# Feed-forward of a local transformer: squares, log-exponent pairs and scalings placed between GELUs

### What is the reference?

```python
def ffn_layer(x, g, bln, W1, b1, W2, b2):
    mu = x.mean(-1, keepdims=True)
    var = ((x - mu) ** 2).mean(-1, keepdims=True)
    xn = (x - mu) / jnp.sqrt(var + 1e-05) * g + bln
    hg = xn @ W1 + b1
    a, gate = jnp.split(hg, 2, -1)
    return a * jax.nn.gelu(gate, approximate=False) @ W2 + b2
for i in range(DEPTH):          # 6
    x = attn_layer(shift_tokens(x), Wqkv[i], q_scale[i], k_scale[i], Wo[i]) + x
    x = ffn_layer(shift_tokens(x), ln_g[i], ln_b[i], W1[i], b1[i], W2[i], b2[i]) + x
```

### Which lines change?

On ScalarE the GELUs of group 1 are no longer one unbroken series: the square of group 2 goes behind the first GELU of group 0, the log-exponent pair of group 2 behind the first GELU of group 1, the square of group 3 behind the second, the scaling of group 2 behind the third. The table loads are written out where the function changes, and the pairs of groups 0 and 1 have none. On VectorE the centring of group 3 goes ahead of group 1's gated products, and the first of these ahead of the normalising of group 2. In the attention block the two matmuls that prime PSUM banks 4 and 5 with the mask are made in the first layer only.

```diff
-                        for r in range(2):
-                            mm = pe.matmul(PS[:, 4 + r, :], k.identb[:, :], MASKB[:, 0, :], start=True, stop=True)
-                        mm.then_inc(s.primed, 1)
+                        if layer == 0:
+                            for r in range(2):
+                                mm = pe.matmul(PS[:, 4 + r, :], k.identb[:, :], MASKB[:, 0, :], start=True, stop=True)
+                            mm.then_inc(s.primed, 1)
...
-                            else:
-                                act.wait_ge(s.primed, layer + 1)
+                            elif layer == 0:
+                                act.wait_ge(s.primed, 1)
...
                         def rstd(g):
-                            nc.scalar.preload_act_table_set(LNEXP)
                             act.wait_ge(s.var_in_psum, n0 + g + 1)
...
-                        square(0)
-                        rstd(0)
-                        scale_and_bias(0)
-                        square(1)
-                        rstd(1)
-                        scale_and_bias(1)
-                        square(2)
-                        gelu(0)
-                        rstd(2)
-                        square(3)
-                        scale_and_bias(2)
-                        gelu(1)
-                        rstd(3)
-                        scale_and_bias(3)
-                        gelu(2)
-                        gelu(3)
+                        for g in range(2):
+                            square(g)
+                            rstd(g)
+                            scale_and_bias(g)
+                        nc.scalar.preload_act_table_set(GELU)
+                        gelu(0, 0)
+                        square(2)
+                        for m in range(1, FM):
+                            gelu(0, m)
+                        gelu(1, 0)
+                        nc.scalar.preload_act_table_set(LNEXP)
+                        rstd(2)
+                        nc.scalar.preload_act_table_set(GELU)
+                        gelu(1, 1)
+                        square(3)
+                        gelu(1, 2)
+                        scale_and_bias(2)
+                        for m in range(3, FM):
+                            gelu(1, m)
+                        nc.scalar.preload_act_table_set(LNEXP)
+                        rstd(3)
+                        nc.scalar.preload_act_table_set(GELU)
+                        scale_and_bias(3)
+                        for g in range(2, NG):
                             for m in range(FM):
...
+                                gelu(g, m)
...
                         centre(2)
-                        gated(0)
+                        gated_from(0, 0)
+                        centre(3)
+                        gated(1, 0)
                         normalise(2)
-                        centre(3)
-                        gated(1)
+                        gated_from(1, 1)
                         normalise(3)
```

More of the change, by code:

```diff
@@ L28 @@
 LNEXP = "natural_log_exp_and_others"
+GELU = "gelu_and_others"
 class Names:
@@ L2193, in scale_and_bias @@
                             op.then_inc(s.affine, 1)
-                        def gelu(g):
-                            nc.scalar.preload_act_table_set("gelu_and_others")
-                            for m in range(FM):
[L2198 to L2203, removed]
@@ L2219, in _, with gelu @@
-                        gelu(2)
-                        gelu(3)
+                        def gelu(g, m):
+                            act.wait_ge(s.gate_in_psum, FM * (n0 + g) + m + 1)
+                            if m < FM - 1:
+                                act.activation(GL[:, m % 2, :], PS[:, 4 + 2 * (m % 2) + 1, :], ACT.Gelu, bias=b1g[:, m:m + 1]).then_inc(s.gelu, 1)
+                            else:
+                                r = slice(GATE_AT, GATE_AT + FL)
+                                act.activation(GL[0:FL, m % 2, :], PS[r, LAST, :], ACT.Gelu, bias=b1g[r, m:m + 1]).then_inc(s.gelu, 1)
@@ L2239, in normalise, with gated, copy_rest, gated_from @@
                             op.then_inc(s.xnormed, 1)
[L2241 to L2248, removed]
+                        def gated(g, m):
+                            r = rows(m)
+                            if m < FM - 1:
+                                dve.wait_ge(s.a_in_psum, (FM - 1) * (n0 + g) + m + 1)
+                            dve.wait_ge(s.gelu, FM * (n0 + g) + m + 1)
+                            dve.scalar_tensor_tensor(out=H[0:r, g % 2, m, :], in0=PS[0:r, 4 + 2 * (m % 2), :], scalar=b1a[0:r, m:m + 1],
+                                                     in1=GL[0:r, m % 2, :], op0=ALU.add, op1=ALU.mult).then_inc(s.h, 1)
+                        def copy_rest(g):
                             dve.wait_ge(s.h, FM * (n0 + g) + FM + 2)
                             dve.tensor_copy(H[GATE_AT:GATE_AT + last, g % 2, FM - 1, :], H[0:last, g % 2, FM - 1, :]).then_inc(s.rest, 1)
+                        def gated_from(g, m):
+                            for i in range(m, FM):
+                                gated(g, i)
+                            copy_rest(g)
                         def add_kept(g):
@@ L2283, in _ @@
                         add_ffn(0)
-                        gated(2)
+                        gated_from(2, 0)
                         add_ffn(1)
-                        gated(3)
+                        gated_from(3, 0)
                         add_ffn(2)
```

### What does the profiler show before the change?

How to read it: one execution, slowest core, us unless ns; L and a number is a source line. 1 busy time by engine, 2 the same in 40 slices (tenths; PEclk the granted TensorE clock), 3 DMA queues, 4 the chain that set the end, 5 groups by cost and what they waited for, 6 DMA issues and landing times. The chain is left out here.

```text
span 4186.5 us, 67530 instructions
## 1 busy us (share of the span) xinstructions
PE 3797.7 (91%) x26131; PEld 2088.1 (50%) x26131; DVE 2319.6 (55%) x3258; ACT 2080.0 (50%) x3718; POOL 1679.4 (40%) x1620
## 2 busy tenths in 40 slices
PE   6868985979999999999999999999999999998755
PEld 4433333646644565446654566446654466545423
DVE  3573555568832786248742677238852588324533
ACT  2554443557732676337743577327753377424411
POOL 0530312067720776127730577117741377200045
PEclk9998997999999999999999999999999999998877
DMA  4001000021110111101120111101101011100396
GB/s 151 1 1 43 0 0 11 2 94 29 31 67 4 34 29 25 62 20 29 32 74 0 30 32 31 62 16 28 29 20 63 25 29 30 49 0 11 96 290 193
DMA packets 95675, 185.65 MB, mean 44 GB/s; under 512 B 14088, under 2 KB 46592, under 8 KB 94336
## 3 DMA queue, kind: packets, MB, share of 16 engines
q1 hardware_dynamic: 87152, 169.28, 13.5%
q0 software_dynamic: 6144, 9.44, 1.2%
q10 hardware_dynamic: 2064, 2.62, 0.2%
HBM read 112.45 MB, written 20.09 MB: 32 GB/s over the span
## 5 line engine op out<-in xcount | busy, mean ns | idle before, releaser
L1712 PE MATMUL PS<-locw,X 128*128 128x512 f32 x2304 | 1057.7, 595 | 9.0 <-DVE locm L1936 9.0
L1999 POOL TENSOR_TENSOR locm<-locm 128x512 f32<-128x512 f32 x384 | 489.2, 1274 | 542.4 <-DVE locm L1936 542.4
L1712 PEld LDWEIGHTS PS<-locw,X 128*128 128x128 f32 x2304 | 409.8, 191 | 403.7 <-issue 328.0
L2009 POOL TENSOR_TENSOR locm<-locm,locrn 128x512 f32<-128x512 f32 x384 | 393.0, 1045 | 367.1 <-ACT locrn L1833 367.1
L1934 DVE TENSOR_TENSOR locm<-PS,loctab 128x512 f32<-128x512 f32 x384 | 265.5, 691 | 328.6 <-ACT locsq L1823 328.1
L2124 PE MATMUL PS<-locxn,locw 128*128 128x512 f32 x960 | 427.2, 602 | 19.9 <-DVE loch L2247 19.9
L2016 POOL TENSOR_TENSOR locpr<-locpr,locrs 128x512 f32<-128x512 f32 x384 | 391.7, 1041 | 130.0 <-DVE locrs L1963 114.0
L1867 ACT ACTIVATE locva<-PS 128x512 f32<-128x512 f32 x192 | 115.1, 599 | 427.8 <-issue 389.5
L2124 PEld LDWEIGHTS PS<-locxn,locw 128*128 128x128 f32 x960 | 182.8, 192 | 261.5 <-issue 231.7
L2247 DVE SCALAR_TENSOR_TENSOR loch<-PS,locvec,locgl 128x512 f32<-128x512 f32 x144 | 106.8, 749 | 353.7 <-PE PS L2124 264.2
L1936 DVE TENSOR_TENSOR locm<-PS,loctab 128x512 f32<-128x512 f32 x384 | 261.2, 680 | 0.0
(11 more groups left out here) (330 smaller groups left out, 6473.6 us busy)
## 6 DMA issues: line engine op xcount, KB each, us to landing
locve<-locva SPq DMA_DIRECT2D x372, 128.0 KB, 2.3
locw<-in_L2f_wqkv SPq DMA_DIRECT2D x36, 512.0 KB, 9.3
BIG<-in_L3f_gu SPq DMA_DIRECT2D x16, 768.0 KB, 8.7
moe_sums<-none SPq DMA_DIRECT2D x2, 4352.0 KB, 23.6
locw<-in_L2f_w SPq DMA_DIRECT2D x6, 1386.0 KB
BIG<-moe_sums SPq DMA_DIRECT2D x16, 512.0 KB, 9.7
moewp<-in_L3f_gu SPq DMA_DIRECT2D x10, 768.0 KB, 16.3
loctab<-in_L2f_tabs SPq DMA_DIRECT2D x6, 1024.0 KB, 12.3
```

What stands on the lines that cost most here:

```text
L1712: mm = pe.matmul(PS[:, o % 2, :], k.X[:, j, at - j:at - j + P], W[:, j, col:col + G], start=j == 0, stop=j == KD - 1)
L1999: pool.tensor_tensor(M1[:, j, :], M1[:, j, :], M2[:, x, :], ALU.add).then_inc(s.paired, 1)
L2009: pool.tensor_tensor(heads(M1[:, j, :]), heads(M1[:, j, :]), RN[:, i, x, :].unsqueeze(2).to_broadcast([P, 8, HD]), ALU.mult).then_inc(s.re ...
```

### What were the times without the change?

| | |
|---|---|
| time, median of 3 runs | 4170.01 us (4161.97 to 4177.0) |
| span of the profiled execution | 4186.5 us |
| TensorE busy | 3797.7 us (91%) |
| VectorE busy | 2319.6 us (55%) |
| ScalarE busy | 2080.0 us (50%) |
| GpSimd busy | 1679.4 us (40%) |
| mean granted TensorE clock | 0.957 |

### What did the forecast say?

The prediction took TensorE to set the pace in the six layers' feed-forward. Per layer it summed 0.49 + 2.82 + 1.80 = 5.1 us, 31 us for six layers, giving 4139 us, range 4127 to 4152.

### Did it help?

New time over old: 0.9939, so faster.

The changed kernel takes 4146.86 us (median of four runs, 4141.99 to 4155.73) against 4172.19 us for the kernel before (four runs, 4161.97 to 4177.0, three of them those of the table above): a ratio of 0.9939, 95% interval 0.9921 to 0.9957, or 25.3 us less (18 to 33). The profiled execution after has a span of 4153.9 us, 32.6 us under the one before.

The account below looks back on a forecast made before the run.

Parts of the forecast that it names:

- The place of the gain: Feed-forward of six local-transformer layers: TensorE's waits for VectorE's gated product, 19.9 us in all, go with no wait left.
- The forecast way to slower: Group 1's second and third GELUs each stall TensorE like the old one, with slow clock: about 4195 us; slower 0.03.
- the two moves that it named: New order: group 1's first GELU ahead of the log-exponent pair on ScalarE, centring ahead of the gated product on VectorE.
- The slow clock: After group 1's pause, granted clock 0.56: 24 products take 12.26 us instead of 10.46, 1.80 us more per layer.
- The waits themselves: TensorE's idle time before the third block of up-products: 0.49 us in group 0, 2.82 us in group 1, per layer.
- The priming products: Left-out products last 0.59 us, but ScalarE's table load and mask writing run beside them: at most 0.5 us in all.

### Why was the prediction right in its time and missed in three of its steps?

Main cause: TensorE waited 0.49 us in group 0 and 2.82 us in group 1 of each layer's feed-forward for a gated product that came late, because the GELU ahead of it stood behind work for the next group, in group 1 behind a square that itself waited 2.55 us. The change takes both waits away. In the traces they had cost 3.85 us a layer, 23.1 us in all, of a measured 25.3 us (18 to 33). The prediction said 4139 us, 31 us less, in a range of 4127 to 4152; 4146.86 us were measured.

**The place of the gain held.** The prediction said that the waits for VectorE's gated product, 19.9 us over six layers, would go entirely, since the fourth block of group 1 is due 10.3 us after the first and its product is ready after 8. The product was ready 8.1 us after, and the idle time on those products is 0.0. The forecast way to slower, one more stall behind two loads, a square and a scaling, did not come about for that reason.

**Of the two moves that it named, one was not needed.** The prediction listed all that stood ahead of group 1's first GELU: two table loads, the log-exponent pair, the next group's square with its wait of 2.55 us for VectorE's centring, and a scaling. Of the new order it then named two moves as the cure, that GELU going ahead of the pair and the centring going ahead of the gated products. With the pair and its two loads put back ahead of the GELU, the kernel took 0.9931 of the time before (0.991 to 0.9951), as the change did, without any wait. What had held the GELU was the waiting square, and the scaling behind it. With these two moved behind later GELUs and nothing else changed, the wait of 2.82 us was gone and the ratio 0.9952. With the centring alone made earlier, the wait fell to 0.59 us and the ratio was 0.9965. Of the 3.31 us of idle time in a layer the first cure takes away 2.82 us and the second 2.23; moving the pair was not needed. No run moves the GELU ahead of the pair alone, so whether that would have been a third cure is not shown.

**The table loads left out are not the gain.** The change also drops 18 of the 48 table loads in the feed-forwards, 23.1 us of ScalarE's busy time, a sum that happens to equal the cost of the waits. With only the square and the scaling moved, all 48 loads were made, and the kernel still took 20 us less. Of the waits, that run keeps the 0.49 us of group 0; with the square of group 2 alone put behind group 0's first GELU, those go, at a ratio of 0.9975 (0.9958 to 0.9992).

**The slow clock was counted in every layer.** The prediction took 1.80 us of half-speed products behind the pause in one layer and multiplied by six, 10.8 us. In the profiled execution before it follows in four layers of six, at 1.70 us each; in two kernels that keep the pause it follows in three of six and one of six. That is 8 of 18, 15.0 us over three executions, so 5.0 us for one. The term was about twice too large.

The Trainium skill, page "TensorE: Matmul & The Clock Gate", Part 1 on the HAM clock gate, section "What's actually happening", states that the number of slow products of one kernel varies from run to run with the phase of the gate at the kernel's start. Behind a pause the traces show such a variation too, since the same pause of 2.82 us is followed by 24 products in 10.57, 12.26 or 13.64 us; no run here shows the phase.

**The waits themselves were priced too low.** The prediction took the idle time written in the rows, 3.31 us a layer. From the start of one stage to the start of the next the trace shows 3.85 us: each pause costs 0.27 us more than its row says, 3.2 us in six layers. The two errors partly cancel: 23.1 + 5.0 = 28 us, where 31 were forecast. That they go opposite ways is luck, and the measured 18 to 33 us hold both sums, so the time alone does not test these two terms.

**The priming products were worth next to nothing, as said.** The prediction counted at most 0.5 us for leaving out the two matmuls that prime the attention's banks. Left out alone they gave a ratio of 1.0011 (0.9994 to 1.0028). A layer's attention, from its first VectorE instruction to the first up-product, takes 358.53 us in the kernel before and 358.48 after: ScalarE's table load of 1.28 us and its mask writing of 1.03 us run at the same time, and the first square still starts 2.4 us after the block in both kernels.

The prediction also priced the table loads by their rows, 1.28 us. The Trainium skill, page "ScalarE: Activation LUTs", section "What ACT_TABLE_LOAD costs", states about 1283 ns for the load and about 1380 ns of drain with it. The load agrees. The drain is not seen here: between the end of a GELU at 1733.36 us and the start of the logarithm at 1734.67 lie 1.31 us, so the sums go by the rows.

What stays open: the time measured leaves 18 to 33 us, so the share of the slow clock in the median can't be told from these runs more closely than from the count of layers.

### What carries over to other kernels?

Where an engine that feeds the matmuls also works ahead for the next group, look for the one item of that work that waits itself; moving that item, or making what it waits for earlier, frees the rest. Work that merely takes time may stay where it is if it fits: here the pair and its two loads did, while the square and the scaling, left in place without their wait, still cost 0.59 us of idle time in each layer. Price a pause of TensorE from the start of one stage to the start of the next, not by the idle time in its row. Before a side effect seen in one layer is multiplied by the number of layers, look at the other layers.

### What did the runs show of the hardware that was not expected?

The clock drops after some pauses and not after others of the same length. Behind a wait of 2.82 us in front of the up-products, these ran slowly in 8 of 18 layers; in the slowest case the granted clock was 0.50, the level of 1.2 GHz, over 5.9 us. Behind waits of 0.49 and 0.59 us, 30 in four traces, none was slow. Behind TensorE's idle time at the start of a layer (1.76 us in the kernels before and after) the distance between layers was 1.3 to 1.7 us longer, beyond what slow products in the feed-forward explain, in 6 of the 35 starts of the seven traces; the granted clock in the second and the sixth layer's start before was 0.56 and 0.55. With the priming products left out there was one such start too, with a granted clock of 0.55, so these products do not decide it.
